# Attention scores by single fp32 matmuls in four row groups, in place of three fp32r products each, with new engine orders and PSUM banks

## The edit

Queries and keys are kept in full fp32 (`q_s`, `k_s`), written by ScalarE alone, and each half of a head's scores is one fp32 matmul instead of three fp32r ones. VectorE's four instructions for lower parts go, and ScalarE's copy frees the bank. The buffers that held them were also the landing place of transposed weights at the start, for which `turned_2` and `turned_3` are added. The eight banks hold their tiles in new cycles, and the lists of TensorE, VectorE, ScalarE and GpSimd are put in a new order; some steps cross the border of an iteration (on TensorE `turn_1` 2 and 3, `attend_1` 1 and both `own_and_messages_3` go from the end of one to the beginning of the next). Waits get a name and are left out if it is in `IMPLIED`, whose sets are all empty. The lists of the other three engines change in the same manner as the one shown.

```diff
 BANKS = (
-    (("t3_0", 3), ("s5", 3), ("t3_6", 3), ("t2_", 1), ("av_", 1), ("wh10", 0), ("m3_0", 3),),
-    (("s4", 3), ("w2_1", 1), ("e2", 0), ("hid", 1), ("wh11", 0), ("m3_1", 3),),
-    (("a3", 4), ("t3_3", 3), ("t3_4", 3), ("f2", 1), ("e3", 0), ("s1", 2), ("t1_3", 0),),
-    (("av2", 1), ("s6", 3), ("t3_5", 3), ("t3_7", 3), ("wh01", 0), ("x3t", 3), ("t1_2", 0),),
-    (("t3_1", 3), ("s7", 3), ("o0", 3), ("wh00", 0), ("t1_0", 0), ("s0", 2), ("av1", 0),),
-    (("xt", 2), ("m0", 2), ("f", 0), ("e1", 0), ("k", 2), ("y", 1), ("s3", 2),),
-    (("v", 3), ("t3_2", 3), ("w2_0", 1), ("a", 2), ("e2_", 1), ("o1", 3), ("o", 3), ("t1_1", 0), ("av0", 0),),
-    (("av3", 1), ("m1", 2), ("e0", 0), ("x2t", 2), ("q", 2), ("s2", 2),),
+    (("av2", 1), ("s4", 3), ("m1", 2), ("f", 0), ("t3_7", 3), ("e0", 0), ("x2t", 2), ("q", 2), ("wh11", 0),),
+    (("t1_2", 1), ("m3_1", 4), ("s6", 3), ("w2_0", 1), ("f2", 1), ("o1", 3), ("o", 3), ("s1", 2),),
+    (("m3_0", 4), ("s7", 3), ("t3_5", 3), ("e2_", 1), ("e2", 0), ("hid", 1), ("y", 1),),
+    (("t1_3", 1), ("av3", 1), ("t3_3", 3), ("a", 2), ("e3", 0), ("x3t", 3),),
+    (("av1", 1), ("s5", 3), ("t3_6", 3), ("wh01", 0), ("k", 2), ("wh10", 0), ("s0", 2),),
+    (("a3", 4), ("m0", 2), ("o0", 3), ("t2_", 1), ("t1_1", 0), ("s3", 2),),
+    (("t3_0", 3), ("t3_1", 3), ("t3_2", 3), ("w2_1", 1), ("wh00", 0), ("av_", 1), ("s2", 2),),
+    (("v", 3), ("xt", 2), ("t3_4", 3), ("e1", 0), ("t1_0", 0), ("av0", 0),),
 )
 
 DEPTH = 4
+
...
+IMPLIED = {
+    mybir.EngineType.SP: frozenset(),
+    mybir.EngineType.Pool: frozenset(),
+    mybir.EngineType.Activation: frozenset(),
+    mybir.EngineType.DVE: frozenset(),
+    mybir.EngineType.PE: frozenset(),
+}
...
 def wait(eng, sem_value):
-
-    sem, value = sem_value
-    if value > 0:
+    sem, value, *bank = sem_value
+    if value > 0 and not (bank and bank[0] in IMPLIED[eng.engine]):
         eng.wait_ge(sem, value)
 
...
-        q_h, q_l = lower_sb("q_h", [P, K, N]), lower_sb("q_l", [P, K, N])
-        k_h, k_l = lower_sb("k_h", [P, K, N]), lower_sb("k_l", [P, K, N])
+        q_s, k_s = sb("q_s", [P, K, N]), sb("k_s", [P, K, N])
+        turned_2, turned_3 = sb("turned_2", [P, K, N]), sb("turned_3", [P, K, N])
-        turned_out = [[given[n][:].rearrange("p k n -> p (k n)") for n in pair] for pair in (("q_h", "q_l"), ("k_h", "k_l"))]
+        turned_out = [[n[:].rearrange("p k n -> p (k n)") for n in pair] for pair in ((q_s, k_s), (turned_2, turned_3))]
-        banks.setup_bank = 0
+        banks.setup_bank = 1
...
-            def qk_upper(b, tile, dst, bias, done):
+            def qk_copy(b, tile, dst, bias):
                 if b == 0:
                     act.wait_ge(deg_ready, 1)
                 wait(act, banks.filled(tile, b))
 
                 for h in (3, 7):
-                    wait(act, banks.filled(f"s{h}", b - 1))
+                    wait(act, banks.filled(f"s{h}", b - 1, "last "))
                 for m in range(K):
                     last = nc.scalar.activation(dst[:, m], banks.half(tile)[:, m], ACT.Identity, bias=bias[:, m:m + 1])
-                last.then_inc(done, 1)
+                last.then_inc(banks.was_read(tile, b)[0], 1)
...
-            def qk_lower(b, tile, dst, hi, bias, hi_ready):
-
-                dve.wait_ge(hi_ready, b + 1)
-                for m in range(K):
-                    last = nc.vector.scalar_tensor_tensor(out=dst[:, m], in0=banks.half(tile)[:, m], scalar=bias[:, m:m + 1],
-                                                          in1=hi[:, m].bitcast(F32), op0=ALU.add, op1=ALU.subtract)
-                last.then_inc(banks.was_read(tile, b)[0], 1)
-
-            def queries_lower(b):
-                qk_lower(b, "q", q_l, q_h, bq_c, q_hi)
-
-            def keys_lower(b):
-                qk_lower(b, "k", k_l, k_h, bk_c, k_hi)
...
                 for t in range(T):
-                    for n, (q, k) in enumerate(((q_h, k_h), (q_h, k_l), (q_l, k_h))):
-                        for j in range(4):
-                            at, tile = DH * j, f"s{4 * g + j}"
-                            ins = nc.tensor.matmul(banks.half(tile)[:, t], q[at:at + DH, g, rows_cut(t)],
-                                                   k[at:at + DH, g], start=(n == 0), stop=(n == 2), tile_position=(at, 0))
-                            if t == T - 1 and n == 2:
-                                ins.then_inc(banks.filled(tile, b)[0], 1)
+                    for j in range(4):
+                        at, tile = DH * j, f"s{4 * g + j}"
+                        ins = nc.tensor.matmul(banks.half(tile)[:, t], q_s[at:at + DH, g, rows_cut(t)],
+                                               k_s[at:at + DH, g], start=True, stop=True, tile_position=(at, 0))
+                        if t == T - 1:
+                            ins.then_inc(banks.filled(tile, b)[0], 1)
 
...
 
             def iteration(i):
+                on(i, 1, turn_1, 2)
+                on(i, 1, attend_1, 1)
+                on(i, 4, own_and_messages_3, 0)
+                on(i, 3, turn_3, 0)
+                on(i, 1, turn_1, 3)
                 on(i, 1, attend_1, 2)
-                on(i, 3, turn_3, 0)
+                on(i, 4, own_and_messages_3, 1)
                 on(i, 3, project_v)
                 on(i, 3, turn_3, 1)
                 on(i, 1, attend_1, 3)
+                on(i, 4, aggregate_3)
                 on(i, 2, turn_x1)
-                on(i, 4, aggregate_3)
                 on(i, 3, scores, 1)
                 on(i, 3, turn_3, 2)
+                on(i, 3, turn_3, 3)
                 on(i, 2, own_and_messages_1, 0)
-                on(i, 3, turn_3, 3)
+                on(i, 2, own_and_messages_1, 1)
                 once(i, 0, s_wa)
-                on(i, 2, own_and_messages_1, 1)
                 on(i, 1, project_2, 0)
                 on(i, 3, turn_3, 4)
                 on(i, 1, project_2, 1)
+                on(i, 0, coeff_rows_1)
                 on(i, 2, aggregate_1)
+                on(i, 1, coeff_rows_2)
                 on(i, 3, turn_3, 5)
-                on(i, 1, coeff_rows_2)
-                on(i, 0, coeff_rows_1)
                 on(i, 3, attend_3, 0)
                 on(i, 3, turn_3, 6)
                 on(i, 3, turn_3, 7)
@@ -1427,27 +1424,22 @@
                 on(i, 0, pairs_1)
                 on(i, 3, attend_3, 1)
                 on(i, 0, project_1, 0, 1)
+                on(i, 2, turn_x2)
                 once(i, 0, s_wa2)
-                on(i, 2, turn_x2)
                 on(i, 1, turn_2)
                 on(i, 3, project_o)
                 on(i, 0, turn_1, 0)
                 on(i, 1, attend_2)
-                on(i, 2, project_qk, "k", 1)
                 on(i, 2, project_qk, "q", 0)
                 on(i, 0, turn_1, 1)
+                on(i, 2, project_qk, "k", 1)
                 on(i, 1, feed_forward_1)
                 on(i, 0, project_1, 1, 0)
                 on(i, 1, feed_forward_2)
+                on(i, 2, scores, 0)
                 on(i, 3, turn_x3)
+                on(i, 0, attend_1, 0)
                 on(i, 0, project_1, 1, 1)
-                on(i, 2, scores, 0)
-                on(i, 0, attend_1, 0)
-                on(i, 0, turn_1, 2)
-                on(i, 3, own_and_messages_3, 0)
-                on(i, 0, attend_1, 1)
-                on(i, 3, own_and_messages_3, 1)
-                on(i, 0, turn_1, 3)
 
             pipeline(iteration)
```

More of the change, by code:

```diff
@@ L65, in count, with filled, was_read @@
         return b * len(shifts) + (len(shifts) * shifts[i] - sum(shifts) + i + 1)
[L67 to L71, removed]
+    def filled(self, tile, b, last=""):
+        return self.full[self.place[tile][0]], self.count(tile, b), f"filled {last}{tile}"
+    def was_read(self, tile, b, last=""):
+        return self.read[self.place[tile][0]], self.count(tile, b), f"read {last}{tile}"
     def vacant(self, tile, b):
@@ L294, in load_xt @@
                 for tile in ("wh00", "wh01", "wh10", "wh11", "f"):
-                    wait(sp, banks.filled(tile, b - 1))
+                    wait(sp, banks.filled(tile, b - 1, "last "))
                 sp.dma_start(xt_s[:], rows_of(xt, b)).then_inc(xt_loaded, 16)
@@ L387, in x2_const @@
                 pool.wait_ge(x2_ready, b + 1)
-                wait(pool, banks.was_read("o", b - 1))
+                wait(pool, banks.was_read("o", b - 1, "last "))
                 nc.gpsimd.tensor_tensor(x2b[:], x2[:], both(BO), ALU.add).then_inc(x2b_ready, 1)
@@ L421, in iteration @@
                 on(i, 3, inverse_root, 3)
+                on(i, 0, probs_1, 2)
+                on(i, 0, probs_1, 3)
                 on(i, 3, x3_const)
-                on(i, 0, probs_1, 2)
                 on(i, 1, inverse_root, 0)
-                on(i, 0, probs_1, 3)
+                on(i, 2, probs_3, 0)
                 on(i, 1, scale_gamma)
+                on(i, 1, residual_1)
+                on(i, 0, heads_lower, 0)
+                on(i, 2, probs_3, 1)
+                on(i, 0, heads_lower, 1)
```

(160 more changed lines are left out.)

87 lines of the change are left out of this document (24 added, 63 removed).

## What the kernel has to compute

```python
# 8 heads of 32; h is [32, 256, 256]
q, k, v = split_heads(h @ Wq.T + bq), split_heads(h @ Wk.T + bk), split_heads(h @ Wv.T + bv)
scores = einsum('bhqd,bhkd->bhqk', q, k) / sqrt(32)
attn = softmax(where(adj == 0, -inf, scores), axis=-1)
out = einsum('bhqk,bhkd->bhqd', attn, v)
return out.transpose(0, 2, 1, 3).reshape(b, n, 256) @ Wo.T + bo
...
x = _layernorm(x + _L0_gnn_ref(...)); x = _layernorm(x + _L1_gnn_ref(...))
x = _layernorm(x + _L2_gnn_ref(...)); x = _layernorm(x + _L3_gnn_ref(...))
```

## Where the time went without the edit

| | before |
|---|---|
| median of 3 runs | 1720.87 us (1720.59 to 1722.19) |
| the profiled execution's own time | 1718.58 us |
| its span | 1716.8 us |
| PE / PEld busy | 1643.1 us (96%) / 1443.2 us (84%) |
| ScalarE / VectorE / GpSimd busy | 1372.1 us (80%) / 1338.1 us (78%) / 1003.4 us (58%) |
| chain that ended last | PE 79%, ACT 10%, DVE 4%, issue 4%, POOL 2% |
| granted TensorE clock, mean | 0.987 |

### Its profile

One profiled execution on the slowest core, in us unless ns is written; L12 is line 12 of the kernel. 1 busy time (PEld: TensorE's weight loads), 2 busy tenths in 40 slices (PEclk: granted clock), 3 DMA queues, 4 the chain that ended last, 5 costly groups with the idle time before them and its releaser, 6 DMA issues.

```text
span 1716.8 us, 40642 instructions
## 1 busy us (share of the span) xinstructions
PE 1643.1 (96%) x13184; PEld 1443.2 (84%) x13184; DVE 1338.1 (78%) x4502; ACT 1372.1 (80%) x3755; POOL 1003.4 (58%) x937
## 2 busy tenths in 40 slices
PE   6779999999999999999999999999999999999985
PEld 5668898888889888889888888988888898888864
DVE  4467888877888887888888778888778888877774
ACT  4568888888888888888888888888888888888753
POOL 1356666556666555666655566665556665556642
PEclk9899999999999999999999999999999999999998
DMA  6000000000000000000000000000000000000000
GB/s 213 7 7 14 14 20 20 20 14 14 18 15 20 20 19 10 17 14 20 20 20 14 13 20 14 20 20 20 14 14 20 14 20 20 20 12 15 8 14 13
DMA packets 34366, 36.10 MB, mean 21 GB/s; under 512 B 2416, under 2 KB 33520, under 8 KB 34160
## 3 DMA queue, kind: packets, MB, share of 16 engines
q1 hardware_dynamic: 32416, 31.93, 6.1%
q10 hardware_dynamic: 1744, 1.58, 0.3%
HBM read 25.12 MB, written 8.39 MB: 20 GB/s over the span
## 4 chain that ended last, share of the span: by engine, by line
PE 79%; ACT 10%; DVE 4%; issue 4%; POOL 2%; DMA 1%; ACTq 0%; POOLq 0%; DVEq 0%
PE bank L1166 48%; PE bank L1183 12%; PE bank L1307 3%; PE bank L1343 3%; PE bank L1370 3%; PE bank L1288 3%; PE bank L1276 3%; DVE x L925 3%; ACT p L528 2%; ACT pt L569 2%; ACT g_key L510 2%; PE bank L1290 2%; ACT p L524 1%; ACT g_query L511 1%; ACT var_eps L476 1%
## 5 line engine op out<-in xcount | busy, mean ns | idle before, releaser
L342 POOL TENSOR_TENSOR p<-p,inv 128x512 f32<-128x512 f32 x416 | 443.7, 1067 | 361.2 <-DVE inv L890 361.0
L528 ACT ACTIVATE p<-p,nmax 128x256 f32<-128x256 f32 x832 | 414.0, 501 | 68.4 <-DVE nmax L856 60.2
L1183 PE MATMUL bank<-ident_s,p 128*128 128x128 f32 x1664 | 251.5, 277 | 9.0 <-POOL p L342 5.3
L1183 PEld LDWEIGHTS bank<-ident_s,p 128*128 128x128 f32 x1664 | 194.1, 142 | 41.9 <-POOL p L342 22.5
L856 DVE CUSTOM_DVE_ANT_0 p<-bank,att_mask 128x256 f32<-128x256 f32 x512 | 192.5, 417 | 22.6 <-PE bank L1183 15.6
L925 DVE TENSOR_SCALAR x<-x,mean_var,rstd 128x256 f32<-128x256 f32 x320 | 186.2, 624 | 25.4 <-POOL rstd L357 23.6
L357 POOL TENSOR_TENSOR rstd<-var_eps,minus_half 128x2 f32<-128x2 f32 x160 | 112.0, 700 | 150.1 <-ACT var_eps L476 150.1
L376 POOL TENSOR_TENSOR heads_l<-elu,heads_h 128x512 fp32r<-128x512 f32 x128 | 167.6, 1311 | 18.1 <-ACT heads_h L587 13.8
L856 DVE CUSTOM_DVE_ANT_0 p<-bank,gat_mask 128x256 f32<-128x256 f32 x320 | 122.3, 419 | 70.5 <-PE bank L1209 39.4
L1166 PE MATMUL bank<-pt_h,feats_h 128*128 128x256 f32 x512 | 153.0, 299 | 5.9 <-DVE pt_l L838 5.9
L528 ACT ACTIVATION_READ_ACCUMULATOR p<-p,nmax 128x1 f32 x832 | 158.5, 190 | 0.0
(11 more groups left out here) (167 smaller groups left out, 5302.1 us busy)
## 6 DMA issues: line engine op xcount, KB each, us to landing
xt_l_given<-in_xt_dram SPq DMA_DIRECT2D x32, 256.0 KB, 2.7
x_s<-in_x_dram SPq DMA_DIRECT2D x32, 256.0 KB, 2.7
out_dram<-x SPq DMA_DIRECT2D x32, 256.0 KB, 2.2
wout_l_given<-in_w_out_dram SPq DMA_DIRECT2D x2, 512.0 KB, 8.7
l_l_given<-in_l_wt_dram SPq DMA_DIRECT2D x4, 256.0 KB, 8.1
rows<-in_row_vectors_dram SPq DMA_DIRECT2D x1, 640.0 KB, 9.1
wh_l_given<-in_w_heads_dram ACTq DMA_DIRECT2D x2, 256.0 KB, 4.4
wh_l_given<-in_w_heads_dram SPq DMA_DIRECT2D x2, 256.0 KB, 4.0
```

The costliest lines, as they stand in the source:

```text
L342: nc.gpsimd.tensor_tensor(probs, probs, spread(inv), ALU.mult).then_inc(done, 1)
L528: last = nc.scalar.activation(probs[:, t], probs[:, t], ACT.Exp, bias=nmax[:, t:t + 1], scale=scale, accum_out=sums[:, t:t + 1])
L1183: ins = nc.tensor.transpose(banks.half(tile)[:, k, rows_cut(t)], src[:, t, rows_cut(k)], ident[:])
```

## A guess before measuring

TensorE was taken as the bound: 64 calls of `scores`, each 0.28 us shorter, give 18 us, with at most 8 us more from slack and 10 us either way for orders and banks. Forecast 1702 us, range 1689 to 1722.

## Timing with the edit

Slower: a run takes 0.61% more time than it did.

| | before | after |
|---|---|---|
| median | 1720.87 us | 1730.93 us (1730.57 to 1736.11) |
| ratio | | 1.0061, 95% interval 1.0044 to 1.0077: slower, by 0.6% |
| profiled execution's own time / span | 1718.58 / 1716.8 us | 1730.57 / 1728.8 us |
| PE busy | 1643.1 us | 1659.5 us |
| ScalarE / VectorE busy | 1372.1 / 1338.1 us | 1379.2 / 1303.4 us |

What follows compares the result with a forecast made beforehand.

Steps and rivals of the forecast that it cites:

- the price of an fp32 matmul: In `scores` on TensorE: a full fp32 matmul of 256 columns costs 0.216 us, so a call takes 0.63 us, 0.28 less.
- four row groups overlap in fp32: In `scores`: fp32 matmuls in four row groups overlap as in column groups, so 8 matmuls make two rounds of 0.216 us.
- The prediction's rival: In `scores`: fp32 matmuls overlap only by pairs, 1.06 us a call, 1731 us; no chance of its own, slower overall 0.12.
- a call costs some 0.20 us beyond its rounds: In `scores` on TensorE: each call takes some 0.20 us at its borders on top of its rounds, before and after.
- TensorE bounds the period: Steady part: TensorE is busy 50.15 of 50.40 us, so the change is worth what it takes from TensorE's stream, 18 us.
- VectorE's four instructions fewer are off the path: VectorE loses four instructions, about 1.9 us a batch, off the path setting the end; slack gives back 8 us at most.
- The orders and banks, taken as 10 us either way: New orders and banks keep TensorE's other work, but may add small waits or shift fill and drain: 10 us either way.

## Review

### Why the prediction was wrong

**The main cause: one fp32 matmul costs twice what was taken for it, and more than the three fp32r matmuls that it replaces.** With the fp32 scores alone, in the old orders and banks, the kernel took 1730.72 us against 1720.45, ratio 1.0058 (1.0039 to 1.0076); the whole change had 1.0061 (1.0044 to 1.0077). A call of `scores` grew from 0.91 to about 1.075 us, and 64 calls x 0.165 us are 10.6 us, where 10.1 were measured. The steady period grew by about as much as its two calls (0.33 us): on average from 50.47 to 50.78 us.

**The step that failed: the price of an fp32 matmul.** A call of `scores` was forecast at 0.63 us, two rounds of 0.216 and 0.20 at its borders, and took 1.07. The prediction read the output projection's row of before, 1.73 us for x8, as eight matmuls of 0.216 us. The code issues four, and each leaves two records, so that one costs 1.73 / 4 = 0.43 us. The fp32 product of probabilities and values has the same trap: x16 are 8 matmuls in two rounds, not 16 in four. A round of fp32r matmuls of the same 256 columns takes 0.12 us: a call has two rounds with one product and six with three, and took 0.44 and 0.91 us, so that one round is (0.91 - 0.44) / 4 = 0.1175. A full fp32 round is 3.7 times as long and replaces three: 2 x 0.43 + 0.20 = 1.06 us a call, against 0.91. With the right count the sum of the same rows gives 64 x 0.155 = 10 us more, about 1731 us, and this is what was measured. The count could have been seen ahead of the run by holding x8 against the loops of `project_o`.

The Trainium skill has a high price for true fp32 in *FP8 and Floating Point Precision*, section TensorE Precision Notes: "True FP32: 4 passes through PE array", beside a reduced fp32 that is truncated. The trace comes close to it: 0.43 us against 0.12 for fp32r is 3.7 times. It doesn't show the passes one by one, as each matmul has two records.

**That four row groups overlap in fp32: right.** Eight matmuls, alone 0.43 us each, would take 3.5 us one after another; a call took 1.07. The Trainium skill states in *TensorE: Matmul & The Clock Gate*, section Part 3: Packing small matmuls, that small matmuls at different tile positions run concurrently; the trace agrees here for fp32, by the same 1.07 us. The prediction's rival, in which the row groups overlap only in pairs, had 1731 us, the right time, but by the wrong mechanism: it doubled the rounds at half the price. Its agreement with the result was luck.

**That a call costs some 0.20 us beyond its rounds: right.** With one fp32r product for each half of the scores the call took 0.44 us, two rounds of 0.12 and 0.20. What makes up the 0.20 us was not measured.

**That TensorE bounds the period, so that its stream gives the sum: right on the side that came, wrong on the side that was forecast.** A longer call came through in full. A shorter one would not have. With two fp32r products (one product added up twice, the lower parts left out) in the new orders, a call of 0.68 us and so near the 0.63 forecast, the kernel took 1720.39 us beside 1721.37 of before, ratio 0.9988 (0.9973 to 1.0002), at a period of 50.23 us. So even at the price that the prediction had, the kernel would have ended near 1719 us and not at 1702. The floor lies only 0.2 us below the old period of 50.45: one fp32r product instead of the fp32 one, which makes the calls 40 us shorter in all, gained 12.6 us at the same 50.23. TensorE's wait for the layer norm that VectorE applies then came 32 times, against 4 in the changed kernel and 33 in the kernel before. With two products it came 4 times at the same period, so that this wait doesn't account for the floor, and what sets it stays open. The profile's busy share hid the floor: TensorE at 50.15 of 50.40 us says that it is nearly never idle, not that the others have room.

**That VectorE's four instructions fewer are off the path: right; their 1.9 us a graph: too much.** With the fp32 scores alone in the old orders, VectorE's busy time fell by 48.6 us, 1.5 a graph, and nothing came of it: TensorE's wait of 0.25 us for the norm stayed in each period. In the whole change it fell by 34.7 us, 1.1 a graph, since each of the 320 norm instructions took 682 ns in the new orders and 624 before.

**The orders and banks, taken as 10 us either way: right.** With three fp32r products (TensorE's work as before, but one product added up three times and the lower parts left out) in the new orders, banks and lists of all other engines, the kernel took 1724.11 us beside 1721.37, ratio 1.0015 (0.9998 to 1.0032). They bear none of the loss that can be shown. But they aren't free to combine: with VectorE's lower steps put back into them the kernel took 1797.86 us, and TensorE waited 60.1 us for the keys' lower part, since the new cycle of banks puts a features tile straight behind the keys and VectorE, at the places tried, frees that bank later than ScalarE does.

### What to carry to other kernels

Before a duration is divided by a row's count, hold the count against the loops of the code: the fp32 matmuls here stand in the trace with two records each, the transposes with one. For a TensorE-bound kernel three fp32r products are cheaper than one fp32 one (0.35 against 0.43 us for 256 columns), so what the fp32 form can win must lie on the engines that make the lower parts, and here they had room already. A gain forecast for an engine that is busy nearly throughout needs a second look at what comes next: this kernel paid all of the 0.33 us a period that was added and gave back only some 0.15 us beyond it.

### What was not expected of the hardware

An fp32 matmul and its weight load leave two records each: 1024 for 512 matmuls of 32 x 256, 374 ns long. The transposes leave one: 1664 for 32 graphs of 13 times 4. Four fp32 matmuls in four row groups take as long as one, so a round of fp32 costs 0.43 us against 0.12 for fp32r, and a call takes some 0.20 us beyond its rounds with either type.
